# One message tile in 128 fetched row by row by ScalarE, into two slots of its own, in a four-layer graph network

### Which function is being tuned?

```python
def _L0_gnn_ref(x, rows, cols, W_in, b_in, Wl, bl, Wg, bg, gamma, beta):   # 6250 nodes, 256 features, 100000 edges
    deg = segment_sum(ones, rows) + 1.0
    dinv = rsqrt(deg)[:, None]
    h = x @ W_in + b_in
    for l in range(4):
        h_scaled = h * dinv
        msg = segment_sum(h_scaled[cols], rows, num_segments=n) * dinv     # the gather and the sum by node
        global_ctx = mean(h, axis=0) @ Wg[l] + bg[l]
        z = relu((h + msg) @ Wl[l] + bl[l] + global_ctx)
        h = layernorm(z) * gamma[l] + beta[l]
    return h

x = x + _L0_gnn_ref(_layernorm(x), src, dst, ...)
x = x + _L0_ffn_ref(_layernorm(x)[None], ...)      # graph attention over 131072 edges, 4 experts, top 2
```

### What does the change do?

Tiles 126, 254, ... 766 of a layer, six of 784, are no longer gathered by GpSimd. ScalarE fetches their 128 rows with 128 DMAs of one row, eight behind the matrices of each group of eight cells, into two further slots. The loop over pairs of groups, one body before, becomes a loop of 3 whose body is unrolled 16 times, and a rest of 4 with the old body. SyncE waits for these rows before it counts turn 15, 31, ... as landed. The list of the rows is loaded and masked, and the slot numbers are worked out, once, where the cells are listed.

```diff
--- before.py
+++ after.py
@@ -52,7 +52,10 @@
 TILES = M_GNN - (NB - 1)
 GOT_RING = 64
 ROWWISE = TILES // GOT_RING
-ROW_SPACE = (GOT_RING + 1) * D + NB // 7 * P
+SPARSE = 2 * GOT_RING
+ACT_TILES = TILES // SPARSE
+SLOTS = GOT_RING + 3
+ROW_SPACE = SLOTS * D + NB // 7 * P
 REGION = 2 * NB * D + EXPERTS * DC * HID + EXPERTS * HM * D
 
 
@@ -467,6 +470,8 @@
             sp.wait_ge(list_out, 16 * LISTS)
             sp.dma_start(t.row_idx[0:1, :].bitcast(F32).rearrange("o (g e) -> o g e", e=P),
                          lists[0].rearrange("(g r) e -> r g e", r=GOT_RING)[GOT_RING - 1:GOT_RING, 0:ROWWISE, :]).then_inc(rows_listed, 16)
+            sp.dma_start(t.act_idx[0:1, :].bitcast(F32).rearrange("o (g e) -> o g e", e=P),
+                         lists[0].rearrange("(g r) e -> r g e", r=SPARSE)[SPARSE - 2:SPARSE - 1, 0:ACT_TILES, :]).then_inc(rows_listed, 16)
             sp.wait_ge(zero_ready, SET + 1)
             for k in range(HEADS):
                 sp.dma_start(slots.rearrange("(k p s) h -> k p (s h)", p=P, k=HEADS)[k], zero[:, :]).then_inc(slots_out, 16)
@@ -619,7 +624,14 @@
             ch.link(v.tensor_scalar(t.gnn_slot[:, :], tile_i[0:1, 0:M], GOT_RING - 1, None, ALU.bitwise_and))
             ch.link(v.tensor_scalar(second_i, t.gnn_slot[:, :], float(GOT_RING - 1), None, ALU.is_equal))
             ch.link(v.tensor_tensor(second_i, second_i, turn_i, ALU.mult))
-            v.tensor_tensor(t.gnn_slot[:, :], t.gnn_slot[:, :], second_i, ALU.add)
+            sparse_i, extra_i = (a[0:1, 0:M].bitcast(I32) for a in (node_f, step))
+            v.tensor_scalar(extra_i, tile_i[0:1, 0:M], int(math.log2(SPARSE)), 1, ALU.logical_shift_right, ALU.bitwise_and)
+            ch.link(v.tensor_scalar(sparse_i, tile_i[0:1, 0:M], SPARSE - 1, None, ALU.bitwise_and))
+            v.tensor_scalar(extra_i, extra_i, 3.0, None, ALU.add)
+            ch.link(v.tensor_scalar(sparse_i, sparse_i, float(SPARSE - 2), None, ALU.is_equal))
+            ch.link(v.tensor_tensor(sparse_i, sparse_i, extra_i, ALU.mult))
+            ch.link(v.tensor_tensor(t.gnn_slot[:, :], t.gnn_slot[:, :], second_i, ALU.add))
+            v.tensor_tensor(t.gnn_slot[:, :], t.gnn_slot[:, :], sparse_i, ALU.add)
             last_tile = tile_i[0:1, 0:M].rearrange("p (m c) -> p m c", c=CH)[:, :, CH - 1]
             ch.link(v.tensor_scalar(need_i[0:1, :], last_tile, int(math.log2(CH)), None, ALU.arith_shift_right))
             v.tensor_scalar(t.gnn_need[:, :], need_i[0:1, :], float(SET + 1), None, ALU.add)
@@ -631,8 +643,10 @@
             v.tensor_scalar(t.gnn_idx[:, :], idx_h[:, 0:TILES].bitcast(I16), float(-FIELD_BASE), 0.0, ALU.add, ALU.max)
             ch.link(v.tensor_scalar(node_f[:, 0:M], node_h[:, 0:M].bitcast(I16), float(-FIELD_BASE), None, ALU.add))
             ch.link(v.scalar_tensor_tensor(t.gnn_node[:, 0:M], block_f[:, 0:M], float(P), node_f[:, 0:M], ALU.mult, ALU.subtract))
-            ve.wait_ge(rows_listed, 16)
+            ve.wait_ge(rows_listed, 32)
+            v.tensor_scalar(t.act_idx[:, :], t.act_idx[:, :], mask, None, ALU.bitwise_and)
             ch.link(v.tensor_scalar(t.row_idx[:, :], t.row_idx[:, :], mask, None, ALU.bitwise_and))
+            v.tensor_scalar(t.act_idx[:, :], t.act_idx[:, :], float(-FIELD_BASE), 0.0, ALU.add, ALU.max)
             v.tensor_scalar(t.row_idx[:, :], t.row_idx[:, :], float(-FIELD_BASE), 0.0, ALU.add, ALU.max)
             bounds.vector(ve, ch.link, after, below)
             ch.link(v.tensor_tensor(count[:, :], after[:, :], below[:, :], ALU.subtract))
@@ -903,7 +917,8 @@
     SIGNALS = 4
     signals_of = lambda r: len(range(r, TURNS, SIGNALS))
     ROWS = P // RUNS
-    by_rows = lambda n: n % GOT_RING == GOT_RING - 1
+    by_rows = lambda n: n % GOT_RING == GOT_RING - 1 or by_act(n)
+    by_act = lambda n: n % SPARSE == SPARSE - 2
     missing = lambda l, q: sum(by_rows(n) for layer in range(l + 1) for p in range(q % SIGNALS, TURNS if layer < l else q + 1, SIGNALS)
                                for n in range(p * CH, (p + 1) * CH))
     with ExitStack() as c:
@@ -921,7 +936,7 @@
         bias = sb("bias", [P, D])
         mean_col = sb("mean_col", [P, DC])
         mean_wide = sb("mean_wide", [P, DC, P])
-        got = second[:, 0:(GOT_RING + 1) * D].rearrange("p (a b) -> p a b", b=D)
+        got = second[:, 0:SLOTS * D].rearrange("p (a b) -> p a b", b=D)
         hot = sb("hot", [P, 2, CH, P])
         away = sb("away", [P, 2, CH, P])
         spare_space = second[:, NB * D:]
@@ -943,8 +958,9 @@
         gathered = [sem(f"gathered{q}") for q in range(SIGNALS)]
         landed = sem("landed")
         rowwise = [sem(f"rows_in{k}") for k in range(2)]
+        act_rows = [sem(f"rows_in_act{k}") for k in range(2)]
         near = sb("near", [P, NB * P])
-        bounds = node_bounds(nc, t, c, sem, "g_", gat_list, near, second[:, (GOT_RING + 1) * D:(GOT_RING + 1) * D + GRP * P], t.whole_gat[:, :], t.whole_gat_i, ps[:, 1, 0:NB])
+        bounds = node_bounds(nc, t, c, sem, "g_", gat_list, near, second[:, SLOTS * D:SLOTS * D + GRP * P], t.whole_gat[:, :], t.whole_gat_i, ps[:, 1, 0:NB])
         attention_step, bounds_done = sem("attention_step"), sem("bounds_done")
         below, after, some_edges, slot_i, at_end = (sb(n, [P, NB]) for n in ("below", "after", "some_edges", "slot_i", "at_end"))
         nc.all_engine_barrier()
@@ -988,6 +1004,9 @@
                     sp.wait_ge(gathered[r], (l * signals_of(r) + q // SIGNALS + 1) * (16 * CH) - 16 * missing(l, q))
                     if part == RUNS - 1 and g < ROWWISE:
                         sp.wait_ge(rowwise[g % 2], 16 * P * (l * len(range(g % 2, ROWWISE, 2)) + g // 2 + 1))
+                    a, within = divmod(q, 2 * RUNS)
+                    if within == 2 * RUNS - 1 and a < ACT_TILES:
+                        sp.wait_ge(act_rows[a % 2], 16 * P * (l * len(range(a % 2, ACT_TILES, 2)) + a // 2 + 1))
                     sp.sem_inc(landed, 1)
                 if l + 1 < LAYERS:
                     for i in range(NG):
@@ -1031,13 +1050,33 @@
                 nc.scalar.activation(hot[:, k, :, :].rearrange("p a b -> p (a b)"), away[:, k, :, :].rearrange("p a b -> p (a b)"),
                                      ACT.Relu, scale=-1.0, bias=1.0).then_inc(hot_ready[k], 1)
 
+            def hots_of(l, i, k):
+                act.wait_ge(summed[k], SET + l * IT + i)
+                distances(i * (2 * CH) + k * CH, k)
+                build_hot((l * IT + i) * 2 + k, k)
+
+            def fetch_rows(tile, odd, p):
+                at = load_values(nc, act, t.act_idx[0:1, bass.ds(tile * P + p, CH)], NP - 1)
+                for j in range(CH):
+                    act.dma_start(got[p + j:p + j + 1, GOT_RING + 1 + odd, :], table[bass.ds(at[j], 1), :]).then_inc(act_rows[odd], 16)
+
             def hots(l):
-                with act.Fori(0, IT) as i:
+
+                each = SPARSE // (2 * CH)
+                assert 2 * each * CH == P and ACT_TILES % 2 == 0
+                with act.Fori(0, ACT_TILES // 2) as two_tiles:
+                    for odd in range(2):
+                        for m in range(each):
+                            i = two_tiles * (2 * each) + (odd * each + m)
+                            for k in range(2):
+                                hots_of(l, i, k)
+                                if l > 0 and odd == 0 and m == 0 and k == 0:
+                                    for q in range(2):
+                                        act.wait_ge(table_in[q], l * (16 * IN_HALF[q]))
+                                fetch_rows(two_tiles * 2 + odd, odd, (2 * m + k) * CH)
+                with act.Fori(ACT_TILES * each, IT) as i:
                     for k in range(2):
-
-                        act.wait_ge(summed[k], SET + l * IT + i)
-                        distances(i * (2 * CH) + k * CH, k)
-                        build_hot((l * IT + i) * 2 + k, k)
+                        hots_of(l, i, k)
 
             def relu(l, i):
                 if i == 0:
@@ -1117,7 +1156,7 @@
                 with pe.Fori(0, IT) as i:
                     for k in range(2):
                         n = l * IT + i
-                        slot = load_values(nc, pe, t.gnn_slot[0:1, bass.ds(i * (2 * CH) + k * CH, CH)], GOT_RING)
+                        slot = load_values(nc, pe, t.gnn_slot[0:1, bass.ds(i * (2 * CH) + k * CH, CH)], SLOTS - 1)
                         need = pe.value_load(t.gnn_need[0:1, bass.ds(i * 2 + k, 1)], min_val=SET + 1, max_val=SET + TURNS)
                         pe.wait_ge(hot_ready[k], SET + n + 1)
 
@@ -1861,6 +1900,7 @@
         t.yT = first.rearrange("p (a b) -> p a b", b=NP)
         t.h = second[:, 0:NB * D].rearrange("p (a b) -> p a b", b=D)
         t.row_idx = second[0:1, ROW_SPACE:ROW_SPACE + ROWWISE * P].bitcast(I32)
+        t.act_idx = second[32:33, ROW_SPACE:ROW_SPACE + ACT_TILES * P].bitcast(I32)
         g = ExitStack()
         gsb = lambda n, s, d=F32: g.enter_context(nc.sbuf_tensor(n, s, d))
```

### What does the profiler show before the change?

The page is one execution under the profiler, slowest core; times in us unless marked ns, Lnnn a source line. Parts: engine busy times, 40 slices in busy tenths (PEclk is TensorE's granted clock), DMA queues, the critical chain, the costliest instruction groups (busy, mean ns, idle before and its releaser), DMA issues. The chain is left out here.

```text
span 6448.8 us, 79469 instructions
## 1 busy us (share of the span) xinstructions
PE 3526.4 (55%) x11172; PEld 2651.4 (41%) x11173; DVE 2721.6 (42%) x6813; ACT 2015.7 (31%) x4828; POOL 4113.1 (64%) x4336
## 2 busy tenths in 40 slices
PE   5212655566565565565666566655534666666520
PEld 3211444445444444444444454444424444444310
DVE  9894343335433333533333443333364222222226
ACT  6002333334333333433333343333332111111100
POOL 0015777777677777277777647777735777777771
PEclk9556778877777777877777777778766888888755
DMA  1003333333333333233333333333314122222244
GB/s 55 0 25 111 107 107 107 107 107 100 108 107 107 107 107 107 81 107 107 107 107 107 87 98 107 107 107 107 107 48 130 37 43 43 43 43 43 43 110 155
DMA packets 332423, 570.54 MB, mean 88 GB/s; under 512 B 90580, under 2 KB 225160, under 8 KB 332024
## 3 DMA queue, kind: packets, MB, share of 16 engines
q0 software_dynamic: 187328, 424.81, 24.6%
q1 hardware_dynamic: 144824, 143.22, 6.8%
HBM read 487.06 MB, written 80.66 MB: 88 GB/s over the span
## 5 line engine op out<-in xcount | busy, mean ns | idle before, releaser
L1014 POOL DMA_INDIRECT region<-gnn_table,gnn_idx x3088 | 2924.5, 947 | 1225.1 <-issue 976.8
L1127 PE MATMUL g_ps<-region,g_hot 128*128 x6656 | 2319.9, 525 | 1571.0 <-SPq L991 1534.3
L1127 PEld LDWEIGHTS g_ps<-region,g_hot 128*128 128x128 f32 x6656 | 1785.8, 275 | 2105.2 <-issue 1726.5
L1194 DVE TENSOR_TENSOR region<-region,g_ps 128x256 f32 x3328 | 1399.9, 421 | 2367.2 <-PE g_ps L1127 1915.2
L1025 ACT ACTIVATE g_away<-iota_f,gnn_node 128x128 f32<-128x128 f32 x3328 | 1017.2, 388 | 2407.2 <-PE g_ps L1127 2394.2
L1518 POOL DMA_INDIRECT x_got<-gat_table,gat_idx x1024 | 977.9, 955 | 312.1 <-issue 312.1
L1579 PE MATMUL x_ps<-region 128*128 128x448 f32 x896 | 412.0, 620 | 382.5 <-ACT region L1629 377.1
L1031 ACT ACTIVATE g_hot<-g_away 128x1024 f32<-128x1024 f32 x416 | 439.6, 1057 | 13.1
L1579 PEld LDWEIGHTS x_ps<-region 128*128 128x128 f32 x896 | 195.0, 221 | 586.5 <-ACT region L1629 396.8
L1682 DVE TENSOR_TENSOR x_e<-x_got,x_adst 128x128 f32<-128x128 f32 x32 | 9.8, 305 | 952.9 <-DMA x_got<-gat_table,gat_idx 952.9
L1591 PE MATMUL x_ps<-region 128*128 128x256 f32 x1568 | 344.5, 380 | 25.0 <-DVE region L1712 25.0
(11 more groups left out here) (352 smaller groups left out, 2036.3 us busy)
## 6 DMA issues: line engine op xcount, KB each, us to landing
region<-gnn_table SPq DMA_DIRECT2D x6144, 1.0 KB
region<-gnn_table,gnn_idx POOLq DMA_INDIRECT x3088
gnn_table<-region SPq DMA_DIRECT2D x28, 896.0 KB, 4.6
y<-region SPq DMA_DIRECT2D x28, 896.0 KB, 4.2
region<-y SPq DMA_DIRECT2D x28, 896.0 KB, 11.7
x_got<-gat_table,gat_idx POOLq DMA_INDIRECT x1024, 2.4
res<-x_run SPq DMA_DIRECT2D x32, 384.0 KB, 2.7
region<-in_x SPq DMA_DIRECT2D x7, 896.0 KB, 9.8
```

The source lines that it names most:

```text
L1014: gp.indirect_dma_start(out=got[:, n % GOT_RING, :], out_offset=None, in_=table, in_offset=bass.IndirectOffsetOnAxis(ap=t.gnn_idx[:, n:n + ...
L1127: last = nc.tensor.matmul(half(4 * k, j), hot[:, k, j, :], got[:, bass.ds(slot[j], 1), :].rearrange("p a b -> p (a b)"), start=True, stop= ...
L1194: ins = v.tensor_tensor(m, m, half(4 * k, j), ALU.add)
```

### What were the times without the change?

| | before |
|---|---|
| median of 3 executions | 6467.07 us (6453.12 to 6470.36) |
| the profiled execution, its span | 6450.45 us, 6448.8 us |
| mean granted TensorE clock | 0.739 of full speed |
| POOL busy | 4113.1 us (64%) |
| PE busy | 3526.4 us (55%) |
| DVE busy | 2721.6 us (42%) |
| ACT busy | 2015.7 us (31%) |
| PE / POOL / DVE / ACT busy in 1800 to 2600 us | 484.52 / 605.17 / 311.39 / 303.96 us |
| DMA share in that stretch | 0.37 |

### What did the forecast say?

The prediction took GpSimd's gathers to set the pace of each layer's message phase: 6467 us, less 30 us for 24 gathers, plus 6 us of waits for products, gives 6443 us, range 6425 to 6478.

### What happened to the run time?

The kernel needs nearly the same time, 0.41% less.

| | before | after |
|---|---|---|
| median of 6 executions | 6467.34 us | 6441.57 us (6428.77 to 6442.0) |
| ratio to before | | 0.9959, 95% interval 0.9948 to 0.9969 |
| the profiled execution, its span | 6450.45 us, 6448.8 us | 6428.77 us, 6427.1 us |
| mean granted TensorE clock | 0.739 | 0.740 |

A forecast was written before the change was run, and what follows sets the result against it.

The forecast's parts named there:

- The cause: Message phase of each layer: GpSimd's gathers set the pace; 24 fewer at 1.25 us each take off 30.0 us.
- ScalarE's work is hidden: Layers: 4.3 us for eight rows plus 3.5 us for matrices, 7.8 us, fits under GpSimd's 10 us a turn.
- Waits behind the shorter turns: Turns 16 and 32 of four layers: GpSimd likely waits for products, 0.75 us lost each, 6 us in all.
- The list work ahead of the layers costs nothing: Ahead of the layers: the added list work falls into VectorE's waits for gathers; no time was charged.
- The strongest way to the other side: Layers: at 0.8 us a row ScalarE paces, 978 against 965 us, ending near 6520 us; slower by over 0.3%: chance 0.17.

### Why was the prediction right, and where its terms were off?

The forecast was 6443 us, in a range of 6425 to 6478; measured were 6441.57 us, against 6467.34 us before.

- **The cause: right, and shown.** The main cause of the 25.8 us is that GpSimd issues 24 indirect gathers fewer, on the path that sets the pace of the message part. The prediction put each at 1.25 us (0.947 us and 0.30 us of issue), 30.0 us in all. With the 24 gathers left out and nothing else changed the kernel was 22.5 us faster, and 29.0 us with the same number left out of another turn; with ScalarE's rows and the list work added and no gather removed it was 2.9 us slower, in an interval that includes no change. In the profiles the four layers, each from its first to its last gather, went from 3861.23 us to 3833.37 us, 27.9 of the 30 us.
- **ScalarE's work is hidden: right, its price too high.** The eight single-row DMAs that ScalarE issues behind a group of eight cells were put at 4.3 us, from SyncE's pace for such rows; ScalarE took 3.04 to 3.35 us for them, 0.38 to 0.42 us a row, and 6.75 us for a whole group (2867.19 to 2873.94 us) where 7.8 us were forecast. GpSimd needs 9.2 us for a group on average. With half as many rows again the kernel was still 23.6 us under before.
- **Waits behind the shorter turns: one place of two, and too large.** A turn is eight tiles, and every sixteenth turn of a layer now has six gathers, the first two of them turns 15 and 31. The prediction charged 0.75 us of waiting for products to each of turns 16 and 32 in four layers, 6 us in all. In the profile after, turn 16 waited 1.04 us in the third layer alone (0.7 us more than its issue time), the first gather of turn 17 there waited 0.39 us, and turn 32 never waited, there or in the profile of any other kernel that leaves the pace to GpSimd. The 0.75 us stood on no row: the wait at turn 8 before the change, behind a turn of seven gathers, was 0.35 us, 0.30 us of it issue. The step also took the wait for certain, but it needs a low TensorE clock as well, as the eight cells before it are multiplied. In the profiles of the four kernels with six gathers in turn 15 and GpSimd setting the pace, it was there in the ten layers with a granted clock of 0.61 to 0.68 at that place (0.98 to 1.71 us) and in none of the six with 0.77 to 0.82. The kernel before, with seven gathers in turn 15, had it in no layer, at 0.66 to 0.68 in three of them.
- **The list work ahead of the layers costs nothing: wrong.** The prediction let it fall into VectorE's waits. Those did absorb VectorE's time, but some of GpSimd's gathers beside it were stretched from 0.94 us to 1.2 to 2.3 us, and GpSimd is on the path there. The kernel before has such gathers too; after, they lost 2.1 us more, and the first gather of the layers came 2.1 us later. In the kernel that kept all gathers the same work cost about 1 us.
- **So the forecast was near partly by luck.** 6 us of waits were charged and nothing for the list work. In the profile after, the waits beyond issue time come to 0.8 us and the list work to 2.1 us, so 27 us of gain are left from the 30; measured were 25.8 us by the medians and 21.7 us by the two profiles. The rest isn't settled. 2.4 us of it lie behind the last gather, in code that is the same in both, and a mean gather of 949 ns in place of 947, seen in two of the runs, is already worth 6 us.
- **The strongest way to the other side did not occur.** The prediction named it: at 0.8 us a row, ScalarE would need 9.9 us for a group and pace the layers in GpSimd's place, 6520 us. Its mechanism is real: with 24 row DMAs behind a group, 11.88 us a group, ScalarE set the pace and the kernel took 7263.0 us. With 16, 9.24 us a group, it was at the edge: 20.0 us under before, 3.5 us over the kernel with 12.

### What carries over to other kernels?

If one engine issues without a pause, count its instructions: what another engine can issue in its own idle time is worth the issue time of what it replaces, until the helper's time for a round reaches the pace of the first. Work out that ratio first (6.75 of 9.2 us here). No cost could be seen up to 12 rows a group, 9.24 of 9.2 us was the edge, and 11.88 us cost over 800 us. Then look at the places where the paced engine becomes faster: two savings in one turn may meet a wait that a saving in the turn before would not. And work that one engine hides in its own waits can still slow its neighbour, so look at what the engine on the path does at that time.

### What did the runs show of the hardware that was not expected?

- Indirect gathers of GpSimd were stretched from 0.94 us to as much as 2.39 us beside VectorE's operations, and ended about 0.82 us after the end of such an operation. It needs no wide one: beside operations on a single partition alone, of 0.6 to 1.0 us each, two gathers took 1.34 and 1.24 us (from 482.64 and 485.53 us, after the change). Beside VectorE's reductions of 1.09 us (L369) others kept their 0.94 us. The Trainium skill, DMA: Bandwidth & Descriptors, section "SWDGE vs HWDGE vs iDMA", says that DMAs issued from ScalarE and SyncE have their descriptors made by hardware and are immune to VectorE's lock; no run here had such rows beside that work.
- 3072 more row DMAs, and 9216 in the run with three times the rows, left the mean gather at 946 to 947 ns. A second eight rows with row numbers already loaded took 2.4 us against 3.04 us for the first.
- The TensorE clock granted in the same place of the same program differed from layer to layer (0.65 to 0.81 in the kernel after). Eight cells' matmuls took 5.1 to 5.4 us at 0.77 to 0.82 and 6.1 to 6.8 us at 0.61 to 0.68, and with a turn of six gathers beside them that decided whether GpSimd waited.
